# Setup of a chunked Hadamard feed-forward kernel: peaks from ScalarE's sums, an in-place three-level butterfly, and W_down's rotation moved into the first 16 steps

**Profile.** The page is one execution under the profiler, slowest core; times in us unless marked ns, Lnnn a source line. Parts: engine busy times, 40 slices in busy tenths (PEclk is TensorE's granted clock), DMA queues, the critical chain, the costliest instruction groups (busy, mean ns, idle before and its releaser), DMA issues.

```text
span 1590.8 us, 103543 instructions
## 1 busy us (share of the span) xinstructions
PE 1445.5 (91%) x40744; PEld 1288.6 (81%) x40744; DVE 1299.7 (82%) x7436; ACT 1196.6 (75%) x8762; POOL 504.3 (32%) x1545
## 2 busy tenths in 40 slices
PE   0035779999999999999999999999999999999999
PEld 0014668899899998989998999989999999989897
DVE  5988778888888888888888888888888888888873
ACT  2305778888888888888888888888888888888873
POOL 0552333333333333333333333333333333333320
PEclk9995559999999999999999999999999999999999
DMA  8200000000000000000000000000000000000000
GB/s 347 112 0 3 4 4 5 4 5 18 5 18 5 5 18 5 18 5 18 5 18 5 18 5 5 18 5 18 5 18 5 18 5 11 11 5 18 5 18 21
DMA packets 9469, 33.01 MB, mean 21 GB/s; under 512 B 914, under 2 KB 1170, under 8 KB 7827
## 3 DMA queue, kind: packets, MB, share of 16 engines
q1 hardware_dynamic: 8978, 26.40, 4.5%
HBM read 22.20 MB, written 4.19 MB: 17 GB/s over the span
## 4 chain that ended last, share of the span: by engine, by line
PE 86%; DVE 10%; ACT 2%; issue 1%; DMA 1%; SPq 0%; DVEq 0%; ACTq 0%
PE rec L470 52%; PE ps_gate L530 11%; PE ps_up L530 10%; PE ps_y L549 10%; PE ps_had L507 2%; DVE r L744 2%; ACT t_parts L367 1%; DVE peak L602 1%; DMA h<-in_hadamard 1%; DVE wd_buf L635 1%; DVE raw L635 1%; DVE t_parts L674 1%; PE ps_up L457 1%; DVE raw L634 1%; DVE wd_buf L634 1%
## 5 line engine op out<-in xcount | busy, mean ns | idle before, releaser
L367 ACT ACTIVATE t_parts<-r 128x16 f16<-128x16 f32 x2048 | 425.4, 208 | 318.0 <-DVE r L744 227.6
L470 PEld LDWEIGHTS rec<-t_parts,c_lo 128*128 128x128 f16 x16384 | 500.6, 96 | 173.2 <-ACT t_parts L367 127.5
L470 PE MATMUL rec<-t_parts,c_lo 128*128 128x32 f16 x16384 | 585.4, 178 | 39.0 <-ACT t_parts L367 37.5
L470 PE MATMUL rec<-t_parts,c_hi 128*128 128x32 f16 x16384 | 582.3, 178 | 1.5 <-DVE t_parts L674 0.2
L470 PEld LDWEIGHTS rec<-t_parts,c_hi 128*128 128x128 f16 x16384 | 497.1, 96 | 3.3 <-DVE t_parts L674 2.9
L744 DVE TENSOR_REDUCE r<-rec 128x16 f32<-128x64 f32 x2048 | 433.5, 224 | 80.2 <-PE rec L470 34.8
L674 DVE TENSOR_TENSOR t_parts<-t_full,t_parts 128x16 f16<-128x16 f32 x2048 | 359.5, 176 | 148.0 <-ACT t_full L370 144.8
L370 ACT ACTIVATE t_full<-r 128x16 f32<-128x16 f32 x2048 | 408.9, 200 | 0.0
L865 POOL TENSOR_TENSOR p_terms<-p_terms,track 128x96 f32<-128x96 f32 x256 | 98.9, 386 | 303.3 <-ACT p_terms L382 303.3
L549 PE MATMUL ps_y<-wd_buf,hid_hi 128*128 128x512 f16 x512 | 193.7, 379 | 0.2 <-ACT hid_hi L407 0.2
L871 POOL TENSOR_TENSOR r_rest<-p_terms,r_terms 128x96 f32<-128x96 f32 x256 | 99.3, 388 | 228.2 <-ACT r_terms L386 221.7
(11 more groups left out here) (89 smaller groups left out, 2228.9 us busy)
## 6 DMA issues: line engine op xcount, KB each, us to landing
track<-in_w_up SPq DMA_DIRECT2D x1, 4096.0 KB, 15.2
wd_buf<-in_w_gate SPq DMA_DIRECT2D x1, 4096.0 KB, 23.3
raw<-in_w_down SPq DMA_DIRECT2D x1, 4096.0 KB, 27.6
track<-in_x_state SPq DMA_DIRECT2D x1, 4096.0 KB, 12.1
x_res<-in_x_rows SPq DMA_DIRECT2D x16, 256.0 KB, 3.4
out_rows<-y_sb SPq DMA_DIRECT2D x16, 256.0 KB, 2.1
raw<-in_coupling SPq DMA_DIRECT2D x1, 1024.0 KB, 5.6
h<-in_hadamard SPq DMA_DIRECT2D x1, 64.0 KB, 14.8
```

Source lines behind the costliest of these rows:

```text
L367: act.activation(t_parts[:, i % 2, 2 * x:2 * x + 2, 0, :], half(r[:, i, :], x).rearrange("p (k b) -> p k b", b=B), ACT.Tanh, scale=AQ[i] / ...
L470: done = pe.matmul(wide[h][:, 0:copies, 0:moving, o:o + B], w[:, kt, a * P:(a + 1) * P], src.broadcast_to((P, copies, moving, B)), start=( ...
```

**Timings so far.**

| what | value |
|---|---|
| median of 3 runs | 1592.71 us (1592.21 to 1593.55) |
| profiled execution | 1592.55 us, span 1590.8 us |
| TensorE busy | 1445.5 us (91% of the span) |
| VectorE busy | 1299.7 us (82%) |
| ScalarE busy | 1196.6 us (75%) |
| GpSimd busy | 504.3 us (32%) |
| granted TensorE clock, 132 to 190 us | 0.50 |
| granted TensorE clock, 250 to 1560 us | 1.00 |
| issue to landing of W_up, W_gate, W_down (4 MB each) | 15.2, 23.3, 27.6 us, issued at 2.10, 4.29 and 10.81 us |

**Task.**

```python
def _derivative(q, p, drive, coupling, bias):
    i_couple = jnp.tanh(q) @ coupling.T
    dq = q - q ** 3 / 3.0 - p + drive + i_couple + bias
    dp = EPSILON * (q + ALPHA - BETA * p)
    return (dq, dp)
...
def _L0_ffn_ref(input, SU_ug, SU_dp, Wscale_ug, Wscale_dp, W_up, W_gate, W_down):
    ...
    x = input.reshape(-1, n)
    x = fwht(x * SU_ug) / SCALE
    x_up = x @ W_up.T * (Wscale_ug[:INTER] * SCALE)
    x_gate = x @ W_gate.T * (Wscale_ug[INTER:] * SCALE)
    x = jax.nn.silu(x_gate) * x_up
    x = fwht(x * SU_dp) / SCALE
    x = x @ W_down.T * (Wscale_dp * SCALE)
    return x.reshape(input.shape)
```

**Patch.** The matrices arrive in another order (W_down first, in two halves; W_gate last of the weights), and only the first 16 steps' drive is loaded and scaled before the steps; the rest is scaled by ScalarE in the steps, four pieces of 128 columns in each chunk. The scales come from sums of absolute values, which ScalarE accumulates, in place of VectorE's peaks (one scale for all of W_down). VectorE runs three butterfly levels in place, on each half of W_down. The fourth level and the 128 x 128 rotation are two accumulating fp32 matmuls of 128 columns in each stage of the first 16 steps; ScalarE and VectorE split the tile from PSUM in steps 1 to 17. The factor of W_down's columns is no longer in the weights: VectorE multiplies each output chunk by it, in 16 parts of 32 columns, and adds x in 16 more.

```diff
-Y_PARTS = 8
+Y_PARTS = 16
+Y_COLS = N // Y_PARTS
 GU_SHARE = [5, 5, 9, 5]
 GU_ORDER = [(kt, x) for x in (0, 1) for kt in range(KT)] + [(kt, 2) for kt in range(KT)]
 assert sum(GU_SHARE) == 2 * len(GU_ORDER)
-FP16_TOP = 1024.0
+FP16_TOP = 60000.0
+FLY_LEVELS = 3
+TILE_BANKS = 3
...
-        c_raw = raw[:, 0:KT * N]
...
+        c_raw = wd_buf[:, 0:KT * N]
...
+        ps_tile = [ps_gate, ps_up, ps_y0]
...
-        def butterfly(lv):
...
+        def butterfly(h, lv):
+            v = raw[:, h * IT * N // 2:(h + 1) * IT * N // 2].rearrange(
+                "p (g a w) -> p g a w", a=2, w=(1 << lv) * N)
+            return v[:, :, 0, :], v[:, :, 1, :]
...
-            sp.dma_start(gu_raw[0].rearrange("p (k n) -> p k n", k=KT),
-                         w_up.rearrange("(k p) n -> p k n", p=P)).then_inc(gu_in[0], 16)
             sp.dma_start(h128[:, :], hadamard).then_inc(had_in, 16)
+            for h in range(2):
+                tiles = slice(h * IT // 2, (h + 1) * IT // 2)
+                sp.dma_start(raw[:, :].rearrange("p (k n) -> p k n", k=IT)[:, tiles, :],
+                             w_down.rearrange("(k p) n -> p k n", p=P)[:, tiles, :]
+                             ).then_inc(down_in[h], 16)
             sp.dma_start(ident[:, :], identity).then_inc(ident_in, 16)
             sp.dma_start(wsd_row[:, :], ws_down).then_inc(wsd_in, 16)
+            sp.dma_start(gu_raw[0].rearrange("p (k n) -> p k n", k=KT),
+                         w_up.rearrange("(k p) n -> p k n", p=P)).then_inc(up_in, 16)
+            sp.wait_ge(c_lo_split, 1)
             sp.dma_start(gu_raw[1].rearrange("p (k n) -> p k n", k=KT),
-                         w_gate.rearrange("(k p) n -> p k n", p=P)).then_inc(gu_in[1], 16)
...
+                         w_gate.rearrange("(k p) n -> p k n", p=P)).then_inc(gate_in, 16)
+            sp.wait_ge(w_lo_split, 2)
+            head = CHUNK_STEPS * SW
+            sp.dma_start(drive[:, 0:head], x_state[:, 0:head]).then_inc(drive_in, 16)
+            sp.dma_start(drive[:, head:T * SW], x_state[:, head:T * SW]).then_inc(drive_rest_in, 16)
...
             act.activation(warm[:, :], warm[:, :], ACT.Silu).then_inc(table_warm, 1)
+            half_down = IT * N // 2
+            for h in range(2):
+                act.wait_ge(down_in[h], 16)
+                act.activation(wu_lo[:, h * half_down:(h + 1) * half_down],
+                               raw[:, h * half_down:(h + 1) * half_down],
+                               ACT.Abs, accum_out=mass[:, 2 + h:3 + h]).then_inc(dmass_found, 1)
+            act.wait_ge(wsd_spread, 1)
+            act.activation(wsd_all[:, :], ps_had[:, :], ACT.Copy).then_inc(wsd_set, 1)
+            for i, hi in enumerate((wu_hi, wg_hi)):
+                act.wait_ge(gu_in[i], 16)
+                act.activation(hi[:, :], gu_raw[i], ACT.Abs,
+                               accum_out=mass[:, i:i + 1]).then_inc(mass_found, 1)
             for i, hi in enumerate((wu_hi, wg_hi)):
                 act.wait_ge(scale_set, i + 1)
-                act.activation(hi[:, :], gu_raw[i], ACT.Identity,
-                               scale=wscale[:, i:i + 1]).then_inc(w_hi_split, 1)
-            act.wait_ge(wsd_spread, 1)
-            act.activation(wsd_all[:, :], ps_had[:, :], ACT.Copy).then_inc(wsd_set, 1)
+                act.wait_ge(mass_found, i + 1)
+                for h in range(2):
+                    cols = slice(h * KT * INTER // 2, (h + 1) * KT * INTER // 2)
+                    act.activation(hi[:, cols], gu_raw[i][:, cols], ACT.Identity,
+                                   scale=wscale[:, i:i + 1]).then_inc(w_hi_split, 1)
+            drive_v = drive[:, 0:T * SW].rearrange("p (t k b) -> p t k b", k=KT, b=B)
+            def scale_drive(c, kt):
+                steps = slice(c * CHUNK_STEPS, (c + 1) * CHUNK_STEPS)
+                act.activation(drive_v[:, steps, kt, :], drive_v[:, steps, kt, :], ACT.Identity,
+                               scale=S, bias=bias[:, kt:kt + 1]).then_inc(drive_set, 1)
             act.wait_ge(drive_in, 16)
             act.wait_ge(bias_set, 1)
-            drive_v = drive[:, 0:T * SW].rearrange("p (t k b) -> p t k b", k=KT, b=B)
             for kt in range(KT):
-                act.activation(drive_v[:, :, kt, :], drive_v[:, :, kt, :], ACT.Identity, scale=S,
-                               bias=bias[:, kt:kt + 1]).then_inc(drive_set, 1)
+                scale_drive(0, kt)
             act.wait_ge(d_scale_set, 1)
+            act.wait_ge(w_lo_split, 4)
...
-                if s == 3 and n % 2 == 0 and n < 2 * IT:
-                    i = n // 2
+                if s == 3 and 1 <= n <= IT:
+                    i = n - 1
                     tile = slice(i * N, (i + 1) * N)
-                    act.activation(wd_hi[:, tile], raw[:, tile], ACT.Identity,
-                                   scale=dscale[:, i:i + 1]).then_inc(wd_hi_split, 1)
+                    act.wait_ge(tile_rotated, i + 1)
+                    act.activation(wd_hi[:, tile], ps_tile[i % TILE_BANKS][:, :], ACT.Identity,
+                                   scale=dscale[:, 0:1]).then_inc(wd_hi_split, 1)
+                c, kt = n // CHUNK_STEPS + 1, n % CHUNK_STEPS - 4
+                if s == 1 and 0 <= kt < KT and c < CHUNKS:
+                    if c == 1:
+                        act.wait_ge(drive_rest_in, 16)
+                    scale_drive(c, kt)
...
+            pe.wait_ge(wsd_in, 16)
+            pe.wait_ge(ones_set, 1)
+            pe.matmul(ps_had[:, :], ones[0:1, :], wsd_row[:, :], start=True,
+                      stop=True).then_inc(wsd_spread, 1)
+            pe.wait_ge(dmass_found, 2)
+            for h in range(2):
+                last = pe.matmul(ps_y0[:, 0:1], ones[:, :], mass[:, 2 + h:3 + h], start=(h == 0),
+                                 stop=(h == 1))
+            last.then_inc(dmass_spread, 1)
             pe.wait_ge(ident_in, 16)
-            pe.wait_ge(ones_set, 1)
             for i in range(2):
-                pe.wait_ge(peaks_found, i + 1)
-                pe.transpose(ps_had[0:1, 0:P], peak[:, i:i + 1], ident[:, :]).then_inc(peaks_turned, 1)
+                pe.wait_ge(mass_found, i + 1)
+                pe.transpose(ps_tile[i][0:1, 0:P], mass[:, i:i + 1], ident[:, :]).then_inc(mass_turned, 1)
                 pe.wait_ge(top_found, i + 1)
-                pe.matmul(ps_had[:, 0:1], ones[:, :], top[:, 2 * i + 1:2 * i + 2],
+                pe.matmul(ps_tile[i][:, 0:1], ones[0:1, :], top[:, 2 * i + 1:2 * i + 2],
                           start=True, stop=True).then_inc(top_spread, 1)
-            pe.wait_ge(wsd_in, 16)
+            pe.wait_ge(fly_done, 4 * FLY_LEVELS)
             pe.wait_ge(unscale_set, 2)
-            pe.matmul(ps_had[:, :], ones[:, :], wsd_row[:, :], start=True, stop=True).then_inc(wsd_spread, 1)
...
+            pe.wait_ge(d_unscale_set, 1)
             pe.wait_ge(wsd_set, 1)
             pe.wait_ge(had_set, 1)
             pe.wait_ge(c_lo_split, 1)
...
                                      skip_group_check=True)
                 if first + count == PART_MMS:
                     last.then_inc(had_done, 1)
+            def rotate_down(i, s):
+                cols = slice(s * P, (s + 1) * P)
+                low, high = [raw[:, t * N:(t + 1) * N][:, cols] for t in (i % (IT // 2), i % (IT // 2) + IT // 2)]
+                out_cols = ps_tile[i % TILE_BANKS][:, cols]
+                pe.matmul(out_cols, h128[:, :], low, start=True, stop=False, skip_group_check=True)
+                last = pe.matmul(out_cols, (h128_neg if i >= IT // 2 else h128)[:, :], high,
+                                 start=False, stop=True, skip_group_check=True)
+                if s == STAGES - 1:
+                    last.then_inc(tile_rotated, 1)
...
-                        pe.wait_ge(wd_lo_split, 2)
-                    if c < 1:
-                        pe.wait_ge(wd_lo_split, 2 * (i + 1))
+                        pe.wait_ge(wd_lo_split, STAGES * IT)
                     if i == 0 and c > 1:
-                        pe.wait_ge(y_ready, Y_PARTS * (c - 1))
+                        pe.wait_ge(yffn_ready, Y_PARTS * (c - 1))
...
+                if n < IT:
+                    rotate_down(n, s)
...
-            last.then_inc(had_set, 1)
...
+                dve.tensor_scalar(had_m[:, kt, :], h128[:, :], sign, -1.0, ALU.mult, ALU.mult)
+            dve.tensor_scalar(h128_neg[:, :], h128[:, :], -1.0, None, ALU.mult).then_inc(had_set, 1)
+            dve.wait_ge(vec_in, 16)
+            dve.tensor_scalar(bias[:, :], vec[:, V_BIAS:V_BIAS + KT], P_SHIFT, S, ALU.subtract,
+                              ALU.mult).then_inc(bias_set, 1)
+            def fly(h, lv):
+                done = 2 * (FLY_LEVELS * h + lv)
+                a, b = butterfly(h, lv)
+                if lv:
+                    dve.wait_ge(fly_done, done)
+                else:
+                    dve.wait_ge(dmass_found, h + 1)
+                dve.tensor_tensor(a, a, b, ALU.add).then_inc(fly_done, 1)
```

(167 more changed lines are left out.)

10 lines of the change are left out of this document (removed).

**After the run.** Run time went down by 3.7%.

The changed kernel takes 1534.24 us (median of 4 runs, 1533.64 to 1534.64) against 1592.46 us (1591.88 to 1593.55) for the kernel before: a ratio of 0.9633, 95% interval 0.9617 to 0.965.

A forecast was written before the change was run, and what follows sets the result against it. Bound by VectorE before the first stage, then by the chain matmuls, sum, tanh. 1592.7 less 65 us of setup plus 26 us given back made 1554 us, range 1540 to 1573.

The forecast's parts named there:

- The forecast's sum: Setup: W_gate lands near 38 us, its sum ends near 46, ScalarE's splits near 60, VectorE's last half and first tanh at 67.
- what the steps give back: Costs set against the setup's gain of about 65 us: rotation, early splits, scaled drive, output parts and end, together 26 us.
- The rotation, 12 us: First 64 stages: two matmuls each cost 0.1 us beyond the free room at full clock, 0.6 at 0.50; 12 us together.
- The clock: Early stages: the denser work should soon leave the 0.50 clock, where a stage was charged 0.6 us, not 0.1.
- The splits in the early steps, 3 us: The splits in VectorE's early stages were to cost 3 us.
- The scaled drive, 5 us: Scaling the drive in 60 stages of the steps was to cost 5 us.
- The output parts, 4 us: The extra parts of the output operations were to cost 4 us.
- The end, 2.5 us: End of the kernel: 32 short operations for 8, of 0.14 us, were to add 2.5 us.
- The forecast's strongest way to a slower kernel: Two output operations per step and waits for x and y overrun VectorE's room: 72 us, giving 1600; slower in all 0.02.

**Why the predicted time was too high, with the right size for the setup.**

The forecast was 1554 us, and the changed kernel takes 1534.24. **The main cause of the 58 us gained is the setup: the first tanh moved from 132.72 to 67.16 us, 65.6 us earlier, and the forecast had 67.** The forecast's sum was W_gate's landing near 38 us, ScalarE's sum of W_gate to 46, its splits to 60, and VectorE's last half split to 67. The first two links are those of the changed kernel's chain of waits (start us, us, what); the last two are not:

```profile
10.71 27.72 DMA wd_buf<-in_w_gate
...
38.47 6.91 issue
...
45.57 3.61 ACT wu_hi L373
...
49.29 8.88 DVE wu_lo L700 x2
58.17 8.79 DVE wg_lo L700 x2
```

("issue" at 38.47 is ScalarE's running sum, which the view does not name.) From 49.29 us on the chain is VectorE's four half splits back to back, 4 x 4.4 = 17.7 us, which start as soon as ScalarE has the first half of W_up ready. The forecast had these four passes of 4.4 us among VectorE's work, but not on its path. Its own path, ScalarE's last split at 60 us and one pass of VectorE of 4.4, comes to 64.4 and not to the 67 that it wrote. So 67 had the right size, but its last two links don't add up to it, and that it hit within 0.2 us is partly luck.

The butterfly isn't in the chain. With its passes cut to 16 columns, about 25 us less work for VectorE, the first tanh stood at 67.27 us. Before, the splits ended at 57.8 us, and behind them stood the butterfly, the rotation and scaling of the tiles (17.7 us from 104.78 to 122.5) and the peak reduction (8.7 us): nearly all of the 75 us to the first tanh. They no longer stand there. The splits themselves now end at 67.0, 9.2 us later, which leaves 65.6. What each of the three changes to the setup (scales from sums, butterfly beside the loads, rotation in the steps) would give alone was not run.

The passes also became cheaper. In the old setup VectorE shared each level with GpSimd (timeline of the kernel before):

```profile
57.93 10.24 POOL L848 TENSOR_TENSOR wd_buf<-raw 128x2736 f32<-128x2736 f32 x1 [54.73 <-DVE wg_lo L619]
...
62.22 7.39 DVE L635 TENSOR_TENSOR wd_buf<-raw 128x1360 f32<-128x1360 f32 x1
69.64 4.42 DVE L634 TENSOR_TENSOR raw<-wd_buf 128x4096 f32<-128x4096 f32 x1
```

VectorE's 1360 columns took 7.39 us, though 4096 take 4.42; they end 1.4 us behind GpSimd's piece. A level took 69.64 - 57.88 = 11.8 us on two engines. Alone and in place, VectorE takes four passes of 2.33 us from start to start, 9.3 us. The Trainium skill (VectorE: DVE Perf Modes, section "The perf-mode tier table (the rule you actually need)") gives 2293 ns for a `tensor_tensor` of 2048 fp32 elements; the trace agrees with 2.29 us. That the passes are cheaper adds nothing to the 65.6 us, as they are off the chain.

**The step that failed is what the steps give back: 26 us forecast, 6.9 measured.** By its terms:

- *The rotation, 12 us: nothing in sum.* The forecast charged 0.1 us a stage beyond the free room at full clock, and 0.6 at half clock: by these prices 6.4 us for the 64 stages and the rest for some 11 of them at half clock. With the same matmuls put into the kernel before, the time was 1592.84 us against 1593.45 (ratio 0.9996, 0.9987 to 1.0006); with them taken out of the changed kernel it was 1534.9 against 1534.24. The two matmuls of a stage fill 0.53 us between its products (from 81.47 us to the next product at 82.00), and nine fp16 matmuls fill 0.52 in a loaded stage of the kernel before (from 703.30 to the next product at 703.82), which was known to take 1.36 us: at full clock the added work had its room. Those nine, in the kernel before:

```profile
703.30 0.27 PE L530 MATMUL ps_gate<-xh_lo,wg_hi 128*128 128x128 f16 x2
703.41 0.39 PE L530 MATMUL ps_up<-xh_hi,wu_hi 128*128 128x128 f16 x4
703.63 0.33 PE L530 MATMUL ps_up<-xh_hi,wu_lo 128*128 128x128 f16 x3
```

Only two stages at half clock paid (1.89 and 1.61 us in place of 1.39), which makes step 0 0.7 us longer. In steps 9 to 12, with two more matmuls beside the rotation, many stages take 1.40 and not 1.36.
- *The clock.* That the denser work would lift it held: 0.50 before, 1.00 with the rotation. The Trainium skill (TensorE: Matmul & The Clock Gate, section "What's actually happening") says that the gate passes half or all of the clock by how busy the engine has been, 1.2 or 2.4 GHz; the trace agrees with the two levels. Twice the clock took only 0.03 us off a stage, 1.39 to 1.36, of which TensorE's products are but one part beside VectorE's sum and ScalarE's tanh. The forecast had no term for that. It is what pays step 0 back: the fifteen steps after it are 0.7 to 1.0 us shorter in sum.
- *The splits in the early steps, 3 us more: measured 4.1 us less in steps 0 to 37.* They had been in the kernel before already, stretched over 32 steps, with 256 columns at once on VectorE and 512 on ScalarE. The forecast priced the new ones and left out what the old ones had cost. A stage of before with such a split (timeline, step 20):

```profile
257.64 0.22 ACT L367 ACTIVATE t_parts<-r 128x16 f16<-128x16 f32 x1 [0.34 <-DVE r L744]
...
258.43 0.48 DVE L751 SCALAR_TENSOR_TENSOR wd_buf<-raw,dscale,wd_buf 128x256 f16<-128x256 f32 x1
...
259.08 0.21 ACT L367 ACTIVATE t_parts<-r 128x16 f16<-128x16 f32 x1 [0.31 <-DVE r L744]
```

It is 259.08 - 257.64 = 1.44 us long, and the same stage is 1.36 in the changed kernel. In steps 18 to 30 the fourth stage of every second step, which held ScalarE's piece of 0.71 us, goes from 1.54 us to 1.36 in most. Steps 16 to 37, all but rid of both, took 118.78 us before and 115.60 after, and 115.60 without the rotation too. Of steps 0 to 16 the first stages together gave the other 1.0 us: at the same half clock they took 1.45 us before and mostly 1.39 in the changed kernel without the rotation's matmuls, as VectorE's split now comes as 128 columns in each stage. Both are read from the traces; no run moved the splits alone.
- *The scaled drive, 5 us: with all else that is new there, 0.9 us.* With the scaling in place and only the output parts made fewer, steps 37 to 256 took 1204.98 us against 1204.05 before. No run took the scaling out by itself.
- *The output parts, 4 us: 6.1 us.* In an ordinary stage two operations of 32 columns fit, and it stays at 1.36 us. Where they stand beside the split of the rotated rows the sum of the products starts late, and the stage takes 1.59 in place of 1.39 us; with 8 parts of 64 columns, which never meet that split, steps 37 to 256 were 6.1 us shorter. The forecast's strongest way to a slower kernel had them at 0.3 us in each of 240 steps, 72 us.
- *The end, 2.5 us: 4.0 us.* The 32 operations take 3.4 us where eight took 1.14, as forecast: 2.2 us more. Another 1.33 us is a wait for the last chunk's x, which the forecast didn't have. Its load is issued once all additions of the chunk before are done, and with 16 parts the last of these stands in the last step itself: the load goes out at 1525.28 us, behind the start of the last chunk's operations at 1525.03. The steps ahead of those operations hold the remaining 0.5 us. With 8 parts the wait is gone, and the end took 45.2 in place of 48.2 us.

The sum of what was measured is -4.1 + 7.0 + 4.0 = 6.9 us, so that 1590.8 - 65.5 + 6.9 = 1532.2 us, the span of the changed kernel. With the parts of 64 columns the kernel took 1525.41 us, 8.8 us below the change: that is what the 16 parts cost.

**What to carry to other kernels.**

Price added work by the room of the stage that it goes into: if a loaded stage already holds as much and is no longer than an empty one, the price is near zero, and it is not made safer by adding a tenth everywhere. Look apart at the stages that run at the lower clock or hold other work as well. Where work is moved, price what its old place had cost as well as the new one. Here small operations on the engine that closes the chain cost only where they met another one, so look for the stages where two periodic jobs coincide and choose the number of parts so that they don't.

**What the runs showed of the hardware that was not expected.**

- TensorE busy for 14.79 of 20 us in pieces of about 1 us, with idle gaps of 0.35 us, stayed at 0.50 of its clock over the whole stretch from 132 to 190 us. With four more matmul instructions a stage it was at 1.00 from 150 to 220 us, and a stage went from 1.39 to 1.36 us.
- VectorE's fp32 subtraction of 1360 columns took 7.39 us beside a GpSimd one that ran for 10.24 us, and ended 1.4 us after it, though by the 4.42 us of 4096 columns it should take 1.5 us (an estimate). VectorE's 4096 columns, which had started 0.05 us ahead of GpSimd's operation, were not slowed (4.42 us). The 1.4 us behind GpSimd's end are about VectorE's own 1.5, as if the two took turns; no run tried it.
